# State-space and expert layer on eight cores: another order of the shared output groups, the sums' store and load, the next x and the one-hots

**Profile.** The page is one execution under the profiler, slowest core; times in us unless marked ns, Lnnn a source line. Parts: engine busy times, 40 slices in busy tenths (PEclk is TensorE's granted clock), DMA queues, the critical chain, the costliest instruction groups (busy, mean ns, idle before and its releaser), DMA issues.

```text
span 2342.3 us, 34998 instructions; the slowest of 8 cores (2293.6 to 2342.3 us)
## 1 busy us (share of the span) xinstructions
PE 1741.6 (74%) x8659; PEld 737.6 (31%) x8659; DVE 1772.8 (76%) x2218; ACT 1325.5 (57%) x2083; POOL 1478.8 (63%) x1347
## 2 busy tenths in 40 slices
PE   6527877777778857776798977988798869755564
PEld 2213322333333323333343433433343334311121
DVE  5149776878988968989687866777686769677897
ACT  3325446635775644554476655765575647565674
POOL 0326555545566534456688866887697669587795
PEclk9767988979999978888899998998999989977776
DMA  8898798897779965567788997889698998778986
GB/s 191 175 238 256 186 252 212 206 258 211 224 217 243 248 175 153 146 172 244 234 250 253 290 277 242 269 282 307 215 296 253 301 276 208 243 243 255 284 231 201
DMA packets 130074, 551.38 MB, mean 235 GB/s; under 512 B 23890, under 2 KB 33490, under 8 KB 88530
## 3 DMA queue, kind: packets, MB, share of 16 engines
q1 hardware_dynamic: 90244, 365.35, 52.1%
q0 software_dynamic: 26096, 153.91, 26.8%
q10 hardware_dynamic: 13536, 29.89, 3.7%
HBM read 478.56 MB, written 122.16 MB: 256 GB/s over the span
## 4 chain that ended last, share of the span: by engine, by line
DMA 31%; PE 29%; DVE 14%; issue 12%; ACT 6%; POOL 4%; SPq 2%; DVEq 1%; ACTq 0%; POOLq 0%
PE pw L693 7%; DVE hsc L1222 6%; PE pw L719 5%; DMA part<-acc 4%; DMA ddscr<-dd 4%; PE pw L625 4%; DMA xn_r<-xscr 4%; DMA ring<-wsb 3%; DMA htok<-area 3%; DMA xt<-x 3%; PE pw L680 3%; PE pw L641 3%; POOL dBu L1292 3%; DMA out<-area 2%; ACT pdA L887 2%
## 5 line engine op out<-in xcount | busy, mean ns | idle before, releaser
L1292 POOL TENSOR_TENSOR dBu<-rep,bb 128x512 bf16<-128x512 bf16 x1024 | 1175.3, 1161 | 674.0 <-DVE hsc L1222 616.6
L1222 DVE TENSOR_TENSOR_SCAN hsc<-pdA,st,dBu 128x512 bf16<-128x512 f32 x768 | 958.8, 1273 | 203.0 <-ACT pdA L887 158.0
L887 ACT ACTIVATE pdA<-rep,A_sb 128x512 f32<-128x512 bf16 x1024 | 694.5, 687 | 595.1 <-DVE hsc L1222 582.4
L1222 DVE TENSOR_TENSOR_SCAN hsc<-pdA,dBu 128x512 bf16<-128x512 f32 x256 | 304.2, 1213 | 115.1 <-ACT pdA L887 60.6
L719 PE MATMUL pw<-xn_r,ring 128*128 128x512 bf16 x1024 | 278.2, 422 | 63.0 <-DVE area L997 27.7
L680 PE MATMUL pw<-ring,area 128*128 128x512 bf16 x1024 | 260.1, 400 | 35.3 <-DMA ring<-wsb 11.8
L693 PE MATMUL pw<-ring,area 128*128 128x512 bf16 x976 | 237.1, 387 | 29.6 <-ACT area L789 24.2
L802 ACT ACTIVATE th<-pw 128x512 f32<-128x512 f32 x256 | 150.4, 590 | 91.6 <-PE pw L643 31.8
L625 PE MATMUL pw<-xn_r,ring 128*128 128x512 bf16 x480 | 127.7, 418 | 88.3 <-DMA xn_r<-xscr 83.0
L725 PE MATMUL pw<-ring,mid 128*128 128x512 bf16 x512 | 144.7, 434 | 44.7 <-DMA ring<-wsb 13.8
L719 PEld LDWEIGHTS pw<-xn_r,ring 128*128 128x128 bf16 x1024 | 103.8, 105 | 210.5 <-issue 128.9
(11 more groups left out here) (159 smaller groups left out, 1956.2 us busy)
## 6 DMA issues: line engine op xcount, KB each, us to landing
ring<-wsb SPq DMA_DIRECT2D x121, 1024.0 KB
rep<-ddscr SPq DMA_DIRECT2D x256, 256.0 KB
bb<-bscr SPq DMA_DIRECT2D x256, 128.0 KB
orow<-area ACTq DMA_DIRECT2D x78, 256.0 KB
wsb<-ring SPq DMA_DIRECT2D x17, 1024.0 KB, 19.7
ddscr<-dd SPq DMA_DIRECT2D x256, 64.0 KB
acc<-x SPq DMA_DIRECT2D x8, 2048.0 KB
wexb<-wex POOLq DMA_DIRECT2D x16, 1024.0 KB, 12.4
```

The costliest lines, as they stand in the source:

```text
L887: sc.activation(pdA[:, j % 2, :], rep[:, G % 2, n % 4, 0, :], AF.Exp, scale=A_sb[:, G % 8, n:n + 1]).then_inc(s_da, 1)
L1222: v.tensor_tensor_scan(hsc[:, n, :], pdA[:, j % 2, :], dBu[:, j % NDB, :], init, ALU.mult, ALU.add).then_inc(s_scan, 1)
L1292: gp_.tensor_tensor(dBu[:, j % NDB, :], rep[:, G % 2, n % 4, 1, :], bb[:, G % 2, n // 4, :], ALU.mult).then_inc(s_dbu, 1)
```

**Old kernel.**

| | before |
|---|---|
| median of 3 runs | 2338.28 us (2334.14 to 2357.98) |
| the profiled execution's own time | 2343.89 us |
| its span, slowest core | 2342.3 us (cores 2293.6 to 2342.3) |
| granted TensorE clock, mean of die 0 and of die 1 | 0.871, 0.865 |
| PE busy | 1741.6 us (74%) |
| DVE busy | 1772.8 us (76%) |
| ACT busy | 1325.5 us (57%) |
| POOL busy | 1478.8 us (63%) |
| scans, line 1222 | 768 of mean 1273 ns and 256 of mean 1213 ns |
| DMA | 551.38 MB, mean 235 GB/s |
| chain that ended last | DMA 31%, PE 29%, DVE 14%, issue 12%, ACT 6%, POOL 4% |

**Task.**

```python
xn = _layernorm(x)
# attention side
u, v = split(xn @ in_proj_w.T + in_proj_b)
delta = softplus(u @ delta_proj_w.T)
Bmat = u @ b_proj_w.T + b_proj_b            # 8 groups x 16 states
u_conv = silu(causal_conv(u))
h_t = exp(delta_t * A) * h_(t-1) + delta_t * u_conv_t * B_t   # 1024 channels x 16 states
y = (sum over states of h * c_param) * silu(v)
# feed-forward side
shared_out = swiglu(xn @ w_shared_in) @ w_shared_out
hid = swiglu(xn @ w1_shared)
routed_out = sum over the top 2 of 8 experts of prob_e * (hid @ w2[e])
out = x + y + shared_out + routed_out
```

**Modification.** Five of the eight SO groups move to a place between SI and the next U; three stay between DL groups, after the first, third and fifth. YT moves six slots later, except the last, and so does the store of `acc`, except the last; the load of `acc` moves from slot 11 of the stage to slot 25. The loads of x for the second stage lose the bound that held them to slot -6. The one-hots of the token table are built with three instructions for eight columns in place of sixteen.

```diff
         if s + 1 < NCH:
             pr = proj(s + 1)
-            seq += pr[:-8]
-            for a, b in zip(so, pr[-8:]):
-                seq += [b, a]
+            seq += so[:5] + pr[:-8]
+            for n, it in enumerate(pr[-8:]):
+                seq += [it] + (so[5 + n // 2:6 + n // 2] if n % 2 == 0 else [])
         else:
             seq += so
...
-        put(16 * G + 15 + LAGY + 3.9, ("YT", G // 8, G % 8, 0, None, 0))
+        put(16 * G + 15 + LAGY + (3.9 if G == 8 * NCH - 1 else 9.9), ("YT", G // 8, G % 8, 0, None, 0))
...
 for _c in range(NCH):
-    _SP.append((128 * _c + 11 if _c else 4, ("xacc", _c)))
-    _SP.append((128 * (_c + 1) + LAGY + 5, ("out", _c)))
+    _SP.append((128 * _c + 25 if _c else 4, ("xacc", _c)))
+    _SP.append((128 * (_c + 1) + LAGY + (11 if _c < NCH - 1 else 5), ("out", _c)))
...
 for _q in range(4, NT):
-    _SP.append((max(norm_slot(*divmod(XPREV[_q], 4)) + 2, -6), ("xt", _q)))
+    _SP.append((norm_slot(*divmod(XPREV[_q], 4)) + 2, ("xt", _q)))
...
-                    for n in range(8):
-                        h = phi[:, n0 + n:n0 + n + 1]
-                        v.tensor_scalar(one_m[:, n, 0:2 * NBK], io[:, 0:2 * NBK], h,
-                                        float((n0 + n) // 2), ALU.is_equal, ALU.mult)
-                        ins = v.scalar_tensor_tensor(
-                            one_m[:, n, 2 * NBK:], io[:, 0:2 * NBK], h,
-                            cst[:, C_PK:C_PK + 1].broadcast_to([128, 2 * NBK]),
-                            ALU.is_equal, ALU.mult)
+                    mh, ml = one_m[:, :, 0:2 * NBK], one_m[:, :, 2 * NBK:]
+                    sh = [128, 8, 2 * NBK]
+                    link(v.tensor_tensor(ml, io[:, 0:2 * NBK].unsqueeze(1).broadcast_to(sh),
+                                         phi[:, n0:n0 + 8].unsqueeze(2).broadcast_to(sh),
+                                         ALU.is_equal))
+                    v.tensor_tensor(mh, ml, cst[:, C_TT + n0:C_TT + n0 + 8].unsqueeze(2)
+                                    .broadcast_to(sh), ALU.mult)
+                    link(v.tensor_scalar(ml, ml, cst[:, C_PK:C_PK + 1], None, ALU.mult))
```

**After the run.** Run time went down by 3.1%.

| | before | after |
|---|---|---|
| median, same session | 2348.13 us (4 runs) | 2277.08 us (4 runs) |
| ratio | | 0.9686, 95% interval 0.9593 to 0.9779 |
| measured again beside another set of runs of before | 2329.41 us (7 runs) | 2291.65 us (5 runs); ratio 0.9742, 0.9637 to 0.9847 |
| span of the profiled execution | 2342.3 us | 2268.5 us |
| PE, DVE, ACT, POOL busy | 1741.6, 1772.8, 1325.5, 1478.8 us | 1752.5, 1769.2, 1315.5, 1480.8 us |

The kernel is 3.1% faster (2.6% in the second measurement, whose interval overlaps). Some executions of the kernels here show a lower granted clock on one die and take longer; the medians hold them, the ratios leave them out, and for the kernel that moves only the store and load of the sums just one execution is free of it. Every engine does as much work as before, within 1%: what shrank is waiting.

What follows compares the result with a forecast made beforehand. No single engine fills the span; stalls at the seams of the eight stages, where in-order queues meet a transfer, set the time. 2338 - 60 - 35 - 15 + 35 + 10 = 2273 us; predicted 2272, range 2200 to 2342.

Steps and rivals of the forecast that it cites:

- the order of SO: Between SI and U: five SO groups cover TensorE's 83.0 us wait for xn_r in 7 stages; 60 us gain counted.
- the move of the sums: SyncE: ten slots between store and load of acc end the blocking; wait for acc stays; 35 us gain.
- the early x and the one-hots: Second stage's x asked for early, 15 us gain; batched one-hots left at nothing, no row read for them.
- DL groups closer together with two dd buffers: ScalarE's 53.1 us wait for dd's store grows at about half the spacing; cost 35 us.
- the repeated loads: Second SO weight piece likely loaded twice, 7 MB more of 551; cost 10 us.
- the strongest case for a slower kernel: Wait for dd triples, ScalarE's stalls holding up pdA and scans: +106 against 60, about 2384 us; slower by over 1% 0.13.

**Why the prediction was right, and where two of its terms were not.**

**The time and the direction came out as forecast, the split over the causes did not.** 2272 us was forecast with 2200 to 2342, and 2277.08 us was measured. The sum was right partly because its errors cancelled: the order of SO was forecast at a net 15 us (60 of gain less 35 and 10 of cost) and gave about 46; the move of the sums was forecast at 35 us and gave nothing that can be measured; the early x and the one-hots were forecast at 15 us and gave 10. A sum of 65 stands against one of 56, and that it came out so close was luck.

**The main cause: SO between the last SI and the next U covers the reload of xn_r.** Before, TensorE stood 83.0 us at seven seams until xn_r, the input of the next stage's U, had been loaded anew. With five SO groups there, at most 4.2 us of it are left on the cores read. Two runs show that it is the place that counts. The new order of SO by itself took 2288.05 us against 2330.86 (ratio 0.9801, interval 0.9781 to 0.9821), two thirds of the 3.1%, with the wait for xn_r down to 6.3 us. The whole change with the same five groups behind U instead took 2359.24 us (1.0101), and TensorE waited 90.0 us for xn_r again. Against 0.9742 for the whole change that is 0.0359 x 2331 = 84 us for one place in a list, close to the 90.0 us wait. The two ratios come from two chips, and their intervals leave some 25 us either way. What else the later BP, CV and DL groups cost in that run was not isolated.

**I discounted that wait, and should not have.** The forecast counted 60 of the 83 us, on the ground that VectorE was catching up in those stalls. The 84 us point to nearly all of it on the path, and VectorE's timeline of the kernel before shows why: it finishes what was queued and then has nothing for the rest of the pause (core 1; start us, us, line, idle before):

```profile
1155.77 0.66 DVE L1008 SCALAR_TENSOR_TENSOR mid<-th,pw 128x512 bf16<-128x512 f32 x1
1156.35 2.45 DVE L1222 TENSOR_TENSOR_SCAN hsc<-pdA,st,dBu 128x512 bf16<-128x512 f32 x2
1172.14 1.28 DVE L1222 TENSOR_TENSOR_SCAN hsc<-pdA,st,dBu 128x512 bf16<-128x512 f32 x1 [13.34 <-ACT pdA L887]
```

and ScalarE's:

```profile
1170.56 0.69 ACT L773 ACTIVATE u_pad<-pw,bu_sb 128x512 bf16<-128x512 f32 x1 [13.93 <-PE pw L625]
1171.15 0.68 ACT L887 ACTIVATE pdA<-rep,A_sb 128x512 f32<-128x512 bf16 x1
```

VectorE's last scans there end at 1158.8 us. The next one needs `pdA` from ScalarE; in ScalarE's order that instruction stands behind the one that reads U's product (line 773), and U waits for xn_r until 1166.78 us. So the pause of 13.00 us on TensorE became one of 13.93 us on ScalarE and of 13.34 us on VectorE, which lost as long as TensorE did.

**The gain is not the same in each stage.** The moments at which the reload of xn_r is issued mark the stages (core 1, one execution each, us; the last column is the span, so the totals are not the medians):

| | 1 | 2 | 3 | 4 | 5 | 6 | 7 | end |
|---|---|---|---|---|---|---|---|---|
| before | 241.2 | 543.7 | 828.1 | 1153.5 | 1408.4 | 1658.9 | 1909.3 | 2342.3 |
| SO order alone | 237.4 | 554.4 | 835.8 | 1151.3 | 1395.3 | 1628.3 | 1868.5 | 2273.3 |
| after | 231.2 | 539.3 | 819.8 | 1125.9 | 1367.9 | 1602.8 | 1847.8 | 2260.0 |
| five SO groups behind U | 229.2 | 545.1 | 827.8 | 1161.1 | 1414.6 | 1663.0 | 1920.8 | 2333.6 |

With the SO order alone the first interval is 317.0 us against 302.5, so 14.5 us longer; the second gains 3.0; the five later ones gain 9.9, 10.9, 17.5, 10.2 and 28.2 us, where the chain of the kernel before had 18.9, 13.0, 14.0, 13.9 and 16.5 us of xn_r. The loss between the first two moments is no scatter of one core: the mean of the eight goes from 296.4 to 308.4 us there. In the early stages the weights are still being cast and stored, and the chain on core 1 has waits for weight pieces of 15.54 us at 526 and 13.19 us at 568 with the SO order alone, where the kernel before has one of 14.39 us at 516. That an extra load of the second SO piece makes them was not isolated.

**The costs were named rightly, and their size roughly.** DL groups closer together with two dd buffers were forecast to cost 35 us and the repeated loads 10. ScalarE's wait for the store of dd rose from 53.1 to 79.4 us, and the bytes from 551.38 to 559.80 MB. The run with the five groups behind U carries these costs without the covered reload: it stands 0.0143 above the 0.9958 of the early x and the one-hots alone, that is 33 us against the 45 forecast. This is an estimate: it holds if the move of the sums, which that run also has, is worth nothing, and if the place behind U costs nothing of its own. The two costs were not told apart. The stall of dd did not triple, as the strongest case for a slower kernel had it.

**The move of the sums was the term that failed.** `acc`, the sums, is stored at the end of a stage and then loaded with the next x. The forecast said: with ten slots between the store and the load SyncE is no longer held by the store, worth 35 us, while VectorE's wait for acc of 26.4 us stays, as store and first use stay fifteen slots apart. The first half happened: on core 1 SyncE waited 127.7 us for the store before and 16.1 us after. But with the move undone in the changed kernel the ratio is 0.9745, and 0.9742 with it. As a mean of the eight cores, over three and four executions, the kernel with the move was even 12 us longer than the one without (2261.0 against 2249.3 us), where 35 us of gain had been counted. The blocked queue did have a price: VectorE waited for what was issued behind the store, above all for the store of the routed part's hidden tiles. On core 1, before:

```profile
DVE area L997 <- DMA htok<-area: 40.8, 5, 14.6
```

and after:

```profile
DVE area L999 <- DMA htok<-area: 8.0, 2, 4.1
```

TensorE's wait for YT's input, 28.9 us before, went to 1.0 us as well. But VectorE's wait for acc took the place of these gains: 26.4 us in three stages before, 69.2 us in seven after (core 1; 21.7 us with the move undone). With the move as the only change, VectorE's waits for transfers came to 136.8 us on core 1 against 135.4 before: one wait was exchanged for another. SyncE itself now waits longer for the last sum before the store (23.2 us before, 44.9 us after). The fifteen slots were the wrong measure. Slots are an order, not a clock, and the wait depends on when the load is issued. The rows of SyncE around one store, on core 1, show it; the kernel before:

```profile
444.43 0.37 SPq L1440 DMA_DIRECT2D part<-acc  x1
458.08 0.38 SPq L1392 DMA_DIRECT2D acc<-x  x1
```

and the kernel after:

```profile
456.63 0.37 SPq L1442 DMA_DIRECT2D part<-acc  x1
475.60 0.67 SPq L1394 DMA_DIRECT2D acc<-x  x1
```

The blocked queue issued the load the moment the store had landed, 13.7 us later; the unblocked one came to it after 19.0 us. Before, the first use at 488.25 us did not wait for acc, 30.2 us after the load's issue, but VectorE had just stood 14.59 us for a hidden tile's store. After, that wait is gone, and the first use at 495.66 us, 20.1 us after the issue, had waited 5.35 us. It also says that a share of the chain is not a price: the store had 4.5% of it, and with SyncE hardly blocked by it any more nothing measurable came back.

**The early x and the one-hots.** Together they gave 10 us (0.9958); 15 was forecast, all of it for x, and the one-hots were left at nothing for want of a row. That row would have shown a real term. VectorE by form, 850 to 1150 us, core 1 (line, shapes, count | busy us, mean ns | idle before); before:

```profile
L1138 DVE TENSOR_SCALAR xt<-xt 128x78 bf16<-128x78 f32 x64 | 23.2, 362 | 0.0
L1140 DVE SCALAR_TENSOR_TENSOR xt<-xt 128x78 bf16<-128x78 f32 x64 | 19.3, 302 | 0.0
```

and after:

```profile
L1140 DVE TENSOR_TENSOR xt<-xt 128x624 bf16<-128x624 f32 x8 | 12.1, 1516 | 0.0
...
L1143 DVE TENSOR_TENSOR xt<-xt 128x624 bf16<-128x624 bf16 x8 | 9.5, 1191 | 0.8
...
L1145 DVE TENSOR_SCALAR xt<-xt 128x624 bf16<-128x624 bf16 x8 | 3.0, 373 | 0.0
```

42.5 us of VectorE became 24.6. The stretch of each core's trace that holds the one-hots (between the third and the fourth reload of xn_r) became 7.2 us shorter as a mean of the eight cores with these two parts alone, and 9.6 us shorter when they were added to the new order of SO, so most of the 10 us are the one-hots'. Up to the first reload 5.8 and 3.0 us came, which is where the early x acts. Each is one execution, and the two parts were never run apart. The page "VectorE: DVE Perf Modes" of the Trainium skill, in its section on the TRN2 errata, says that small tiles pay a fixed latency each; this trace agrees, with 249 ns as the median of a pass over 78 elements (fp32) and 373 ns over 624 (bf16). Of one kind, a two-input pass over fp32 took 798 ns at its shortest for 624 elements and 1195 ns for 1024, which gives an estimate of some 180 ns that do not depend on the width. The wait of the norms for x fell from 38.5 to 20.5 us with these two parts alone (core 1); only the loads of the second stage's first three tiles had been held by the old bound.

**What to carry to other kernels.**

Where one buffer is reloaded between its last and its next reader, put work that does not touch it between them on the in-order engine, as long as the load takes. Price a move by what comes to be needed first behind it: a wait that leaves the engines behind it idle as well (TensorE, ScalarE and VectorE here) counted nearly in full, and a blocked queue (SyncE here, 127.7 us) was worth nothing measurable, because another wait took its place. Taking a wait off a queue by a later slot also delays the transfer behind it, so count the time from issue to first use, not the slots.

**What the runs showed of the hardware.**

Batched, the first one-hot instruction of 624 elements (line 1140 after) took 798 ns at its shortest but 1754 ns in the median. Its long executions, and those of some narrow ones, go with GpSimd's. In the kernel before, at 966 us on core 1, an instruction of 249 ns in the median took 1.15 us and the next, of 287 ns, 1.23 us; VectorE's timeline:

```profile
966.24 1.15 DVE L1138 TENSOR_SCALAR xt<-xt 128x78 bf16<-128x78 f32 x1
967.31 1.23 DVE L1140 SCALAR_TENSOR_TENSOR xt<-xt 128x78 bf16<-128x78 f32 x1
968.46 0.25 DVE L1138 TENSOR_SCALAR xt<-xt 128x78 bf16<-128x78 f32 x1
```

and GpSimd's:

```profile
965.73 1.60 POOL L1292 TENSOR_TENSOR dBu<-rep,bb 128x512 bf16<-128x512 bf16 x1
967.29 1.14 POOL L1282 TENSOR_TENSOR dd<-uc,dd 128x512 bf16<-128x512 bf16 x1
```

VectorE's two end at 967.39 and 968.54 us, within 0.11 us of the ends of GpSimd's two (967.33 and 968.43), and the third, with GpSimd idle, takes 0.25 us. The page "SBUF — State Buffer" of the Trainium skill (section "SBUF: two separate sides") says that the two engines share a pair of ports: a GpSimd instruction, or a VectorE one in a two-port mode or with two SBUF inputs, holds them to its end while the other blocks. The ends agree with such a lock; that line 1138 is an instruction of those kinds no run shows, and none took GpSimd's work away to prove the cause. In these executions the loss was about the same for a narrow and a wide instruction: 0.90 us on 249 ns, 0.94 us on 287 ns, and 0.96 us between the shortest and the median of the wide one (798 and 1754 ns).
